# An FFN of plain block products rewritten as Strassen products, in a cross-attention and FFN kernel

**Trace summary.** The page is one execution under the profiler, slowest core; times in us unless marked ns, Lnnn a source line. Parts: engine busy times, 40 slices in busy tenths (PEclk is TensorE's granted clock), DMA queues, the critical chain, the costliest instruction groups (busy, mean ns, idle before and its releaser), DMA issues.

```text
span 1066.5 us, 13534 instructions
## 1 busy us (share of the span) xinstructions
PE 993.0 (93%) x5312; PEld 457.4 (43%) x5312; DVE 446.2 (42%) x694; ACT 238.2 (22%) x242; POOL 54.1 (5%) x159
## 2 busy tenths in 40 slices
PE   0558999888999998999999999999999999999998
PEld 0214454444555543333344444444444444444443
DVE  2997786786765473344312121212212121221212
ACT  1774444574454223333310000000000000000000
POOL 1011101221111010000000000000000000000000
PEclk9969999999999999999999999999999999999999
DMA  8997878736548254444453222122222212222200
GB/s 246 335 321 232 309 272 298 252 125 230 199 159 285 98 212 173 157 157 158 157 153 134 99 88 89 44 84 98 88 98 90 91 40 84 98 88 98 93 25 30
DMA packets 42891, 162.35 MB, mean 152 GB/s; under 512 B 4944, under 2 KB 6224, under 8 KB 36432
## 3 DMA queue, kind: packets, MB, share of 16 engines
q1 hardware_dynamic: 42864, 161.98, 44.4%
HBM read 111.56 MB, written 50.40 MB: 152 GB/s over the span
## 4 chain that ended last, share of the span: by engine, by line
PE 74%; DVE 10%; DMA 8%; issue 5%; ACT 1%; SPq 1%; POOL 1%; DVEq 0%; ACTq 0%; POOLq 0%
PE ps L796 20%; PE ps L798 20%; PE ps L797 20%; PE ps L666 9%; DMA r_ctx<-in_ctx 5%; PE ps L721 3%; DVE r_x L890 2%; DVE r_big L880 2%; PE ps L650 1%; DVE stats L893 1%; DVE r_xT L902 1%; ACT r_big L551 1%; DMA r_x<-in_L_ffn_codebooks 1%; DMA x2T_spill<-r_xT 1%; DMA r_ctx<-x2T_spill 1%
## 5 line engine op out<-in xcount | busy, mean ns | idle before, releaser
L796 PE MATMUL ps<-r_big,r_ctx 128*128 128x512 f16 x768 | 291.1, 379 | 0.0
L797 PE MATMUL ps<-r_big,r_ctx 128*128 128x512 f16 x768 | 291.1, 379 | 0.0
L798 PE MATMUL ps<-r_big,r_ctx 128*128 128x512 f16 x768 | 291.1, 379 | 0.0
L666 PE MATMUL ps<-r_big,r_q1T 128*128 128x512 f16 x1024 | 237.2, 384 | 5.5 <-ACT r_big L551 3.8
L1085 DVE SCALAR_TENSOR_TENSOR r_x<-ps,sv,r_x 128x512 f32<-128x512 f32 x64 | 48.0, 750 | 415.7 <-PE ps L798 412.8
L666 PEld LDWEIGHTS ps<-r_big,r_q1T 128*128 128x128 f16 x1024 | 98.4, 99 | 119.6 <-issue 7.6
L797 PEld LDWEIGHTS ps<-r_big,r_ctx 128*128 128x128 f16 x768 | 75.1, 98 | 90.7
L796 PEld LDWEIGHTS ps<-r_big,r_ctx 128*128 128x128 f16 x768 | 75.1, 98 | 90.6
L798 PEld LDWEIGHTS ps<-r_big,r_ctx 128*128 128x128 f16 x768 | 75.1, 98 | 90.6
L796 PE MATMUL ps<-w,r_ctx 128*128 128x512 f16 x256 | 98.2, 383 | 4.1 <-DMA r_ctx<-x2T_spill 4.1
L797 PE MATMUL ps<-w,r_ctx 128*128 128x512 f16 x256 | 97.5, 381 | 0.0
(11 more groups left out here) (102 smaller groups left out, 573.5 us busy)
## 6 DMA issues: line engine op xcount, KB each, us to landing
r_ctx<-x2T_spill SPq DMA_DIRECT2D x32, 1024.0 KB, 6.0
r_ctx<-in_ctx SPq DMA_DIRECT2D x24, 1024.0 KB, 9.2
r_x<-in_x SPq DMA_DIRECT2D x32, 512.0 KB, 4.8
x_spill<-r_x SPq DMA_DIRECT2D x32, 512.0 KB, 5.4
x2T_spill<-r_xT SPq DMA_DIRECT2D x16, 1024.0 KB, 6.5
out<-r_x SPq DMA_DIRECT2D x64, 256.0 KB, 2.6
r_x<-x_spill SPq DMA_DIRECT2D x16, 768.0 KB, 5.1
r_xT<-in_ctx SPq DMA_DIRECT2D x4, 1024.0 KB, 8.8
```

Of the source, the lines that this page charges most:

```text
L666: return pe.matmul(ps[:, n, :], lhs[:, k, :, e], q2[:, k, e, n * NB:(n + 1) * NB], start=(k == 0 and e == 0), stop=(k == KP - 1 and e == 1))
L796: pe.matmul(ps[:, bank, :], xin[:, 0, k, :], w(k, 0), start=(k == 0), stop=False)
L797: pe.matmul(ps[:, bank, :], xin[:, 0, k, :], w(k, 1), start=False, stop=False)
L798: mm = pe.matmul(ps[:, bank, :], xin[:, 1, k, :], w(k, 0), start=False, stop=(k == KT - 1))
```

**Timings so far.**

| quantity | before |
|---|---|
| median of 3 executions | 1070.64 us (1070.14 to 1070.78) |
| span of the profiled execution | 1066.5 us |
| TensorE matmul busy | 993.0 us (93%), 5312 instructions |
| VectorE busy | 446.2 us (42%), 694 instructions |
| ScalarE busy | 238.2 us (22%), 242 instructions |
| DMA | 162.35 MB, mean 152 GB/s |
| first FFN matmul starts at | 358.20 us |

**Reference program.**

```python
x = x + xattn(layernorm(x), ctx)      # x (2, 1024, 2048), ctx (2, 2048, 2048), both sides quantised to 8 bits
x = x + ffn(layernorm(x))

def ffn(x2):                          # x2: 2048 tokens x 2048
    cw = expand(centroids, codebooks)                        # 32 x 2048
    dots = x2 @ cw.T                                         # normalised over the 32, times ln_weight
    m = softmax(dots) > 0.5
    qmask, cmask = any(m, axis=-1), any(m, axis=0)           # tokens; groups of 64 outputs
    W = expand(codes, codebooks)                             # W[o, c*64:(c+1)*64] = codebooks[c, codes[c, o]]
    y = x2 @ W.T + bias                                      # 2048 outputs
    return y * (qmask[:, None] & repeat(cmask, 64)[None, :])
```

**Modification.** The FFN's 2x2 blocks are multiplied in the Strassen-Winograd way. Tokens are paired (tiles 2p and 2p+1), the contraction is halved, and the output blocks are paired (s and s+2), so each of the 16 groups (p, s) has seven products, P1 to P7, of 8 contraction steps by three matmuls. The first 48 steps of the FFN are the products of unsummed tokens, P1, P2 and P4; all further weights and weight sums (T1 to T4, B22 and others) are built between their matmuls, 96 one-hot links instead of 48 parts. A chain of links accumulates in one PSUM bank and is read out after each link: ScalarE writes the high part, VectorE the low part. P1 and -P4 are stored in DRAM. The last 64 steps take P6, P5, P7 and P3 pair by pair, from token sums that VectorE and ScalarE form in place, one pair ahead. ScalarE presets a PSUM bank with the bias or the parked P1, and copies products out that the combinations need again. Loops of the FFN are unrolled. The scale of the weights is 2^12 instead of 2^14.

```diff
+        NP = T // 2
+        STEPS = []
+        for s in range(2):
+            for g in (0, 4):
+                STEPS += [(s, "P1", p) for p in range(g, g + 4)] + [(s, "P2", p) for p in range(g, g + 4)]
+        for s in range(2):
+            STEPS += [(s, "P4", p) for p in range(NP)]
+        NR = len(STEPS)
+        for p in range(NP):
+            for s in range(2):
+                STEPS += [(s, "P6", p), (s, "P5", p), (s, "P7", p), (s, "P3", p)]
+        NS = len(STEPS)
+        NUMBER = {step: n for n, step in enumerate(STEPS)}
+        OPERAND = {"P1": "B11", "P2": "B21", "P4": "T4", "P6": "T2", "P5": "T1", "P7": "T3", "P3": "B22"}
+        SUM = {"P6": (0, 0), "P3": (0, 1), "P7": (1, 0), "P5": (1, 1)}
...
+        def bank(n):
+            s, name, p = STEPS[n]
+            if name in ("P1", "P2"):
+                return p % 4
+            if name == "P4":
+                return 2 + p % 2
+            return s * 2 + (name in ("P5", "P3")) + p % 2 * 4
...
+        SETS = [n for n in range(NS) if STEPS[n][1] in ("P1", "P6", "P5")]
+        PARKS = [n for n in range(NS) if STEPS[n][1] in ("P1", "P4")]
...
+        def chain(n, k, parts):
+            late = n >= 32
+            b = 4 + (chains[late] % 2 if late else chains[late] % 4)
+            chains[late] += 1
...
+        for n in range(NR):
+            for k in range(8):
+                if n == 5 + k // 2:
+                    chain(n, k, [(0, [1], 1, "B11'", 0)])
+                if n == 9 + k // 2:
+                    chain(n, k, [(1, [1], 1, "B21'", 0)])
+                if n == 13 + 2 * k:
+                    chain(n, k, [(0, [2, 0], 0, "T1", 0), (1, [2], 1, "T2", 0), (1, [0], -1, "T4", 0)])
+                if n == 16 + 2 * k:
+                    chain(n, k, [(0, [3, 1], 0, "T1'", after(0, "P2")), (1, [3], 1, "T2'", after(0, "P1")),
+                                 (1, [1], -1, "T4'", 0)])
+                if n == 32 + k:
+                    chain(n, k, [(1, [2], 1, "B22", after(1, "P2")), (0, [2], -1, "T3", after(1, "P1"))])
+                if n == 40 + k:
+                    chain(n, k, [(1, [3], 1, "B22'", after(0, "P4")), (0, [3], -1, "T3'", 0)])
...
+            def store_park(n):
+                s, name, p = STEPS[n]
+                i = PARKS.index(n)
+                sp.wait_ge(y_copied, BY_ACT.index(n) + 1)
+                dst = (p1_dram if name == "P1" else n4_dram)[s, p]
+                sp.dma_start(dst, to_park[i % 2]).then_inc(park_stored[i % 2], 16)
...
+            def set_bank(n):
+                s, name, p = STEPS[n]
+                scale = wunit
+                if name == "P1" and s == 0:
+                    act.wait_ge(bias_0_loaded, 16)
+                    row = bias_0
+                elif name == "P1":
...
+                    row, scale = parked[2 * s], 1.0
+                bank_read(act, n)
+                nc.scalar.activation(ps[:, bank(n), :], row, ACT.Copy, scale=scale).then_inc(bank_set, 1)
...
+            def copy_out(n):
+                s, name, p = STEPS[n]
+                act.wait_ge(y_done, n + 1)
...
+                nc.scalar.activation(dst, ps[:, bank(n), :], ACT.Copy,
+                                     scale=-1.0 if name == "P4" else 1.0).then_inc(y_copied, 1)
...
+            def drain_w_hi(link):
+                act.wait_ge(link_built, link.u + 1)
+                wait(act, y_done, link.free)
+                nc.scalar.activation(W[link.to][:, link.k, 0, :], ps[:, link.bank, :], ACT.Copy).then_inc(w_hi, 1)
...
+            for n in range(NS):
+                if n > 0 and n - 1 in BY_ACT:
+                    copy_out(n - 1)
+                if n == 3:
+                    act.wait_ge(soft_shifted, 1)
+                    nc.scalar.activation(sm[0], sm[1], ACT.Exp).then_inc(soft_exp, 1)
+                if n + 2 in SETS and n >= 2 and n + 2 not in (NR, NR + 1):
+                    set_bank(n + 2)
+                for link in LINKS[n]:
+                    if link.to is not None:
+                        drain_w_hi(link)
+                if n == NR - 1:
+                    set_bank(NR)
+                    set_bank(NR + 1)
+                if split(n):
+                    sums_to_hi(*split(n))
...
-            def y_block(xin, w, bank, before_k=None):
-                for k in range(KT):
-                    if before_k is not None:
-                        before_k(k)
-                    pe.matmul(ps[:, bank, :], xin[:, 0, k, :], w(k, 0), start=(k == 0), stop=False)
-                    pe.matmul(ps[:, bank, :], xin[:, 0, k, :], w(k, 1), start=False, stop=False)
-                    mm = pe.matmul(ps[:, bank, :], xin[:, 1, k, :], w(k, 0), start=False, stop=(k == KT - 1))
...
+            def build_link(link):
+                pe.wait_ge(hot_ready, link.u + 1)
+                if link.first:
+                    wait(pe, w_lo, bank_free(link))
+                elif UNITS[link.u - 1].to is not None:
+                    pe.wait_ge(w_lo, UNITS[link.u - 1].e)
+                for v, cb in ((0, cbh), (1, cbl)):
+                    for e in range(2):
+                        mm = pe.matmul(ps[e * SUB:(e + 1) * SUB, link.bank, :], cb[:, 2 * link.books + e, :],
+                                       hot[link.u % 4][:, e * NB:(e + 1) * NB], start=(link.first and v == 0),
+                                       stop=(v == 1), skip_group_check=True)
+                mm.then_inc(link_built, 1)
+            def y_step(n, at):
+                s, name, p = STEPS[n]
+                if n in SETS:
+                    pe.wait_ge(bank_set, SETS.index(n) + 1)
+                else:
+                    bank_read(pe, n)
+                if name in SUM:
+                    t, half = SUM[name]
+                    pe.wait_ge(sums_lo, 4 * first_piece(p + 1))
+                    parts = sum_set[p % 2].rearrange("q (t v h k m) -> q t h k v m", t=2, v=2, h=2, k=8)
+                    x = [parts[:, t, half, k] for k in range(8)]
+                else:
+                    i = OP_SLOT[n]
+                    pe.wait_ge(op_loaded[i], 16 * OP_SLOT[:n + 1].count(i))
+                    parts = ops[i].rearrange("q (v k m) -> q k v m", v=2, k=8)
+                    x = [parts[:, k] for k in range(8)]
+                w = W[weights(n)]
+                for k in range(8):
+                    if p % 4 == 0:
+                        wait(pe, w_lo, w_part_ready(n, k))
+                    for i, (v, u) in enumerate(((0, 0), (0, 1), (1, 0))):
+                        if 3 * k + i in at:
+                            at[3 * k + i]()
+                        mm = pe.matmul(ps[:, bank(n), :], x[k][:, v, :], w[:, k, u, :],
+                                       start=(name == "P4" and k == 0 and i == 0),
+                                       stop=(k == 7 and i == 2), skip_group_check=True)
                 mm.then_inc(y_done, 1)
+            WHERE = {0: (), 1: (12,), 2: (7, 17), 3: (4, 11, 18)}
+            for n in range(NS):
+                if n == 4:
+                    pe.wait_ge(score_kept, T)
+                at = {m: (lambda link=link: build_link(link)) for m, link in zip(WHERE[len(LINKS[n])], LINKS[n])}
...
+                y_step(n, at)
...
+            def make_hot(link):
+                dst = hot[link.u % 4]
+                wait(dve, link_built, link.u - 3)
+                for slot, uses, user in link.slots:
+                    dve.wait_ge(code_loaded[slot], 16 * (uses + 1))
+                first = code[link.slots[0][0]]
+                if len(link.codes) == 2:
+                    nc.vector.tensor_scalar(dst, first, lane, None, ALU.is_equal).then_inc(code_apart, 1)
+                    dve.wait_ge(code_apart, link.apart)
+                    nc.vector.scalar_tensor_tensor(dst, code[link.slots[1][0]], lane, dst,
+                                                   ALU.is_equal, ALU.subtract).then_inc(hot_ready, 1)
+                elif link.sign < 0:
+                    nc.vector.tensor_scalar(dst, first, lane, -1.0, ALU.is_equal, ALU.mult).then_inc(hot_ready, 1)
+                else:
+                    nc.vector.tensor_scalar(dst, first, lane, None, ALU.is_equal).then_inc(hot_ready, 1)
+            def drain_w_lo(link):
+                dve.wait_ge(w_hi, link.e)
+                w = W[link.to]
+                nc.vector.tensor_tensor(w[:, link.k, 1, :], ps[:, link.bank, :], w[:, link.k, 0, :],
+                                        ALU.subtract).then_inc(w_lo, 1)
...
+            def form_sums(p, h):
...
+                for m in range(4):
+                    nc.vector.tensor_tensor(f[m], raw[:, m // 2, 0, m % 2, piece_cols(p, h)],
+                                            raw[:, m // 2, 1, m % 2, piece_cols(p, h)], ALU.add).then_inc(whole_ready, 1)
+                dve.wait_ge(whole_ready, 4 * i + 4)
+                nc.vector.scalar_tensor_tensor(f[3], f[2], -1.0, f[3], ALU.mult, ALU.subtract).then_inc(sum_step, 1)
+                dve.wait_ge(sum_step, 4 * i + 1)
```

(255 more changed lines are left out.)

315 lines of the change are left out of this document (167 added, 148 removed).

**Outcome.** The edit saved 3.6% of the run time.

| | before | changed | ratio (95% interval) |
|---|---|---|---|
| median | 1070.52 us | 1031.89 us | 0.964 (0.9603 to 0.9676) |
| range of the executions | 1070.14 to 1070.78 us | 1028.16 to 1037.38 us | |
| profiled execution: span | 1066.5 us | 1026.4 us | |

The kernel is 38.6 us faster. Its executions lie 9 us apart where those of before lay within 0.7 us here, and the profile shows the shortest of them, 1028.16 us.

The account below looks back on a forecast made before the run. The prediction took TensorE to bound the FFN and set the end. It summed 1070.6 - 82.7 (products) + 32 (links) - 4.1 (DMA wait) + 22 (stalls) to about 1038 us, and predicted 1036 us, range 1016 to 1060.

Parts of the forecast that it names:

- The products: FFN on TensorE: 384 of 3072 product matmuls go, at 0.215 us each, worth 82.7 us saved.
- The links: FFN weight building on TensorE: 96 links instead of 48 parts, 0.67 us per built part, add 32 us.
- The DMA wait: Start of the FFN: the single 4.1 us wait should go, since operands come in smaller pieces.
- The allowance for stalls: FFN: 18 us mostly in the 16 steps with three chained links, plus 4 us for masks; 22 us added.
- the masks: Early in the FFN: masks hold up VectorE, allowed 4 us.
- the strongest way to the other side: Triple chains: all 48 links wait for the whole ring, 1.2 us extra each, plus late token sums; ends near 1078 us.
- the late token sums: Pair stage: held up by late token sums, part of the case ending near 1078 us; no size of its own.
- The last 64 steps: End of the FFN: should stay on TensorE, as VectorE has an estimated 29 us of work per pair in 41 us.
- the forecast's own sum: Whole kernel: the terms added to the time before give about 1038 us; the stated prediction was 1036 us.

**Why the prediction was right in its sum and wrong in one of its terms.**

**The main cause.** The kernel is faster because the FFN has 384 product matmuls fewer on TensorE, which sets the end. Put back into the changed kernel, as a second pass over the products of P4, 384 matmuls cost 77.1 us (1108.96 against 1031.89 us), more than the whole gain of 38.6 us. Of the 82.7 us that their absence saves at TensorE's rate, building the summed weights takes back more than half: 48 more links (groups of four small matmuls, each of which adds a part to a weight) take an estimated 32 us of TensorE's time, and TensorE waits 17 us for links.

**The products (82.7 us removed).** Right. The last 64 steps run at the price that was used, 24 matmuls of 0.2153 us each, with TensorE busy 331.77 of 331.90 us.

**The links (32 us added).** Right in size on TensorE's own account: a step with two links takes 6.50 us, so a link takes 0.67 us, and there are 48 more of them than parts before. That the time of a link lies on the path was only half true. With half of each link's matmuls taken out the kernel took 1029.61 us, 2.3 us less, which its spread does not tell from nothing; with the code loads issued in time the same edit was worth 16.9 us (1002.27 against 1019.17 us). With six matmuls a link instead of four it lost 12.9 us where an estimated 21 us were added, and its trace has 7.5 us less of waits. In the first 48 steps of the changed kernel TensorE and those that supply the links are close to balance. The four matmuls of a link take 0.67 us where four products take 0.86 us. They go in pairs, each matmul of a pair with 64 columns of its own, and the two of a pair run together. The Trainium skill, "TensorE: Matmul & The Clock Gate", part 3 on packing small matmuls, says that matmuls in different tiles of the array run concurrently; the trace agrees, with both matmuls of a pair recorded within 0.41 us and the next pair 0.22 to 0.24 us behind the first.

**The DMA wait (4.1 us removed).** Right in size: 0.2 us is left of it. That the smaller pieces of the operands are the reason was not tested.

**The allowance for stalls (22 us).** This is the step that failed, in size and in place. 18 us were set down for the 16 steps that build three links, where each link waits for its one-hot and for the eviction of the link before it, and 4 us for the masks that hold up VectorE early. The trace has 4.4 us and 1.8 us. In 13 of the 16 steps only the third link waits, 0.30 us nearly each time: VectorE makes the double one-hot of the next step (0.74 and 1.28 us) between the low parts of the first and the second link, and step 28, which has no such one-hot to make, shows no wait. The second link has seven matmuls of time (1.51 us), into which the evictions of the first (0.60 and 0.69 us) fit. So the strongest way to the other side, an extra 1.2 us for all 48 links of these steps, did not come; 48 times 1.2 us in place of the 18 us end at 1077 us by themselves, so the late token sums that it named had no price. The last 64 steps were expected to stay on TensorE, and did, with 25.6 us of VectorE's work for each pair of tiles where 29 us were estimated.

**What the prediction did not price: late code loads.** The forecast has no term for loads that are issued late. From step 28 on the sync engine stands at an operand load that waits for the running product, and the code loads that the next links need are behind it: issued at 557.01 us, used at 563.81 us by VectorE after 6.55 us of waiting, and TensorE idle for 4.15 us. This and six smaller waits after it are 10.9 us in the profiled execution. Four of the six end with evictions that VectorE makes behind the first token sums, which had begun late behind late one-hots. With the code loads issued ahead of the operand load and of the store beside it, the kernel took 1019.17 us, 12.7 us less, and 0.8 us are left of these waits. The Trainium skill, "DMA: Bandwidth & Descriptors", section "Anatomy of one DMA — SWDGE (gpsimd) path", says that a DMA's semaphore wait is done by the sequencer that issues it, ahead of the dispatch; the trace agrees, with no issue of the sync engine between 543.4 and 555.77 us while code loads that do not need the running product stood behind.

**The sum.** In the profiled spans, 1066.5 - 82.7 + 32.0 - 3.9 + 17.0 (all waits but the DMA's) - 3.2 is 1025.7 us, against 1026.4 us. The 3.2 us are an FFN that begins at 355.0 us instead of 358.2 us; in the traces of all six kernels with the change it begins between 354.2 and 356.4 us. Its cause lies in the attention stage and stays open. So it was luck that 1036 us came near 1031.89 us: an allowance that was 16 us too large stood where 11 us of another wait belonged. The 1036 us also lie 2 us under the forecast's own sum of 1038 us, with no reason given, and the median lies 3.7 us above the execution that was profiled.

**What stays open.** Of the 9 us between executions of the changed kernel nothing is shown, as only the shortest was traced. With the code loads first the executions lie within 4.6 us, but with half of each link and the codes late they lie within 3.7 us, and those of the kernel before, beside both, within 6.2 us; so the spread does not point to the code loads. Of the 12.7 us that the order of issue gave, the traces show 10.0 us.

**What to carry to other kernels.**

When a change removes work from the engine that sets the end, price it by the rate in a stretch where that engine never waits, and do the same with the work it adds; both held here to within a tenth: 384 product matmuls put back cost 77.1 us where the rate gives 82.7 us, and the four matmuls of a link kept their 0.67 us. Then go through the issuing queue in program order: a load that must wait for a buffer holds up all behind it, so loads with an early deadline whose own buffers are free belong ahead of it (12.7 us here). With one slot less in its ring such a load waits for a product one step later, and all that is queued behind it goes out a step later too. An edit that takes work from the busy engine and gives nothing (half of each link's matmuls, 2.3 us here) does not show that the work is free; take the next wait away and try again (16.9 us).

**What was not expected of the hardware.**

A wait of TensorE can cost more than its length. In the kernel with half links TensorE waited 4.28 us at 563.7 us, as long as in the changed kernel (4.15 us), but in the twenty microseconds from 560 us the granted clock was 0.60 and 0.89 of full speed, against 0.83 and 1.00. The clock has two levels, 1.2 and 2.4 GHz, so that is 10.2 us at the lower one against 3.4 us. Ahead of both falls TensorE stood idle at a link; why the lower level held longer in one of them the runs don't show.
